# Mixture of experts on one core: the first group of eight experts dispatched by one-hot matmuls instead of a gather

### Which function is being tuned?

```python
def _L0_ffn_ref(x, gate_w, gate_b, w1, w2, w3, ws1, ws2, ws3):   # E = 64, K = 6, CAP = 64
    scores = jax.nn.softmax(xf @ gate_w.T, axis=-1)
    _, idx = jax.lax.top_k(scores + gate_b, K)
    weights = jnp.take_along_axis(scores, idx, axis=1) * ROUTE_SCALE
    ...
    xb = jnp.zeros((E, CAP, D), xf.dtype).at[se, pos].set(xf[tok], mode='drop')
    h = jax.nn.silu(jnp.einsum('ecd,eid->eci', xb, w1)) * jnp.einsum('ecd,eid->eci', xb, w3)
    yb = jnp.einsum('eci,edi->ecd', h, w2)
    ...
    y = jnp.zeros_like(xf).at[tok].add(contrib * wf[:, None])
    z = jax.nn.silu(xf @ ws1.T) * (xf @ ws3.T) @ ws2.T
    return (y + z).reshape(shape)

x = x + _L0_xattn_ref(_layernorm(x), ctx_768, ...)    # attention, one head
x = x + _L0_ffn_ref(_layernorm(x), ...)               # the mixture above
x = x + _L1_xattn_ref(_layernorm(x), ctx_768, ...)    # attention, 16 heads
x = x + _L1_ffn_ref(_layernorm(x), ...)               # 8 experts, two chosen
```

### What was edited?

The rows of group 0 are no longer gathered. ScalarE and GpSimd split the normalised rows into three bf16 parts whose sum is the row (high, middle, low), in the buffer `parts` that earlier held the parts of the keys; TensorE multiplies each part with group 0's one-hots, 24 matmuls of 128x512 that add up in one bank, in three pieces between the slot numbers of groups 0 and 1. Groups 1 to 7 are gathered as before. Around it the order moves: the third block of the shared expert goes ahead of the second half of the gate's ranks, the fourth behind group 0's hidden matmuls; the first two products of the shared expert go from VectorE to GpSimd; slot numbers are made two groups ahead in the loop, not three. Semaphores `k1_hi` and so on, now used by the rows too, are renamed to `part_hi` and so on.

```diff
+
+        def row_part(part, h2):
+
+            return parts[:, part, half(h2)].rearrange("p (c d) -> p c d", c=4)
+
+        def numbers_bank(g):
+            return bank[2 if g else 7]
...
+            def rows_rest(h2):
+                pool.wait_ge(part_hi, 2 + h2 + 1)
+                pool.tensor_tensor(out=xg[:, h2, :, :], in0=xn[:, 4 * h2:4 * h2 + 4, :],
+                                   in1=row_part(0, h2), op=ALU.subtract).then_inc(part_res, 1)
+
+            def rows_low(h2):
+                pool.wait_ge(part_mid, 2 + h2 + 1)
+                pool.tensor_tensor(out=row_part(2, h2), in0=xg[:, h2, :, :], in1=row_part(1, h2),
+                                   op=ALU.subtract).then_inc(part_lo, 1)
+
+            rows_rest(0)
+            rows_low(0)
             for h2 in range(2):
                 cs = slice(4 * h2, 4 * h2 + 4)
+                if h2 == 1:
+                    rows_rest(1)
                 pool.wait_ge(g_score, h2 + 1)
                 chained(pool.tensor_copy(sparts[:, cs, :, 0], score[:, cs, :]))
                 chained(pool.tensor_tensor(out=sres[:, cs, :], in0=score[:, cs, :],
@@ -524,9 +545,16 @@
                 pool.tensor_tensor(out=sparts[:, cs, :, 2], in0=sres[:, cs, :],
                                    in1=sparts[:, cs, :, 1], op=ALU.subtract).then_inc(g_parts, 1)
             pool.wait_ge(g_parts, 2)
+            rows_low(1)
+            for i in range(2):
+                ih, h2 = SH_PARTS[i]
+                pool.wait_ge(sh_sil, i + 1)
+                pool.tensor_tensor(out=hs[ih][:, half(h2)], in0=hs[ih][:, half(h2)],
+                                   in1=shared_silu(i), op=ALU.mult).then_inc(sh_sb, 1)
+            pool.wait_ge(part_lo, 4)
 
             pool.wait_ge(xn_out, 32)
-            for g in range(NG):
+            for g in range(1, NG):
                 pool.wait_ge(e_id, g + 1)
                 if g >= 2:
...
+            def rows_high(h2):
+                a.wait_ge(ln_out, 3 + h2)
+                a.copy(row_part(0, h2), xn[:, 4 * h2:4 * h2 + 4, :]).then_inc(part_hi, 1)
+
+            def rows_middle(h2):
+                a.wait_ge(part_res, 2 + h2 + 1)
+                a.copy(row_part(1, h2), xg[:, h2, :, :]).then_inc(part_mid, 1)
+
+            a.wait_ge(kd_out, 48)
+            rows_high(0)
             for h2 in range(2):
                 if h2 == 1:
                     normalised_rows(1)
+                    rows_high(1)
                     norm_transposed(3)
                 a.wait_ge(g_sub, h2 + 1)
                 a.activation(score[:, 4 * h2:4 * h2 + 4, :],
                              ra[:, h2 * 256:(h2 + 1) * 256].rearrange("p (c e) -> p c e", c=4),
                              ACT.Exp).then_inc(g_exp, 1)
-            for i in range(4):
-                shared_activation(i)
+                if h2 == 0:
+                    rows_middle(0)
+            shared_activation(0)
+            shared_activation(1)
+            rows_middle(1)
+            shared_activation(2)
 
             def gathered(g):
                 a.wait_ge(e_xgT, g + 1)
@@ -686,14 +729,21 @@
                                  bank[5 + p2][:, 0:2 * SI].rearrange(
                                      "p (j i) -> p j i", j=2)[:, :, 0:I0],
                                  ACT.Silu).then_inc(e_sil, 1)
-                last_onehot(g)
+                if g == 0:
+                    shared_activation(3)
+                else:
+                    last_onehot(g)
                 a.wait_ge(e_gTp, g + 1)
                 a.copy(gT[:, :, :], bank[4][0:I0, :].rearrange(
                     "p (j s) -> p j s", j=NPAIR)).then_inc(e_gT, 1)
-                if g + 1 < NG:
+                if g == 0:
+                    last_onehot(0)
+                elif g + 1 < NG:
                     gathered(g + 1)
                 a.wait_ge(e_Y, g + 1)
                 a.copy(yh, bank[7][:, :].rearrange("p (j d) -> p j d", j=NPAIR)).then_inc(e_yh, 1)
+                if g == 0:
+                    gathered(1)
 
...
@@ -915,9 +965,9 @@
             gate_ranks(0)
             pe.wait_ge(x1_sb, NC)
             shared_hidden(1)
-            gate_ranks(1)
             pe.wait_ge(sh_sil, 1)
             shared_hidden(2)
+            gate_ranks(1)
 
...
@@ -951,14 +1001,26 @@
             def slot_numbers(g):
 
                 pe.wait_ge(e_P, NC * (g + 1))
-                if g >= 1:
+                if g >= 2:
                     pe.wait_ge(e_id, g)
                 for j in range(NPAIR):
                     for c in range(NC):
-                        ins = mm(bank[2][:, 2 * NW * j:2 * NW * (j + 1)], onehot(g, c, j),
+                        ins = mm(numbers_bank(g)[:, 2 * NW * j:2 * NW * (j + 1)], onehot(g, c, j),
                                  sparts[:, c, g * GE + 2 * j:g * GE + 2 * j + 2, :].rearrange(
                                      "p e k -> p (e k)"), start=(c == 0), stop=(c == NC - 1))
                 ins.then_inc(e_W, 1)
+
+            def dispatched(first, n):
+
+                pe.wait_ge(part_lo, 2 + first // 4 + 1)
+                pe.wait_ge(e_P, first + n)
+                for part in range(3):
+                    for c in range(first, first + n):
+                        ins = mm(bank[3][:, :], parts[:, part, chunk(c)],
+                                 onehots[0][:, c * GS:(c + 1) * GS],
+                                 start=(part == 0 and c == 0), stop=(part == 2 and c == NC - 1))
+                if first + n == NC:
+                    ins.then_inc(e_xgT, 1)
 
             def hidden(g):
                 pe.wait_ge(e_xb, g + 1)
@@ -990,24 +1052,30 @@
                 ins.then_inc(e_Y, 1)
 
 
+            dispatched(0, 4)
             pe.wait_ge(g_parts, 2)
             slot_numbers(0)
+            dispatched(4, 2)
+            slot_numbers(1)
+            dispatched(6, 2)
+
+            pe.wait_ge(sh_sb, 3)
+            hidden(0)
             pe.wait_ge(sh_sil, 2)
             shared_hidden(3)
-            slot_numbers(1)
-            gathered_transposes(0)
+            hidden_transposes(0)
+            outputs(0)
+            pe.wait_ge(sh_sb, 4)
+            pe.wait_ge(ld_small, 64)
+            shared_outputs(0)
+            gathered_transposes(1)
             slot_numbers(2)
-            pe.wait_ge(sh_sb, 4)
-            for g in range(NG):
+            shared_outputs(1)
+            for g in range(1, NG):
                 hidden(g)
-                if g + 3 < NG:
-                    slot_numbers(g + 3)
-                if g >= 1:
-                    combine(g - 1)
-                else:
-                    pe.wait_ge(ld_small, 64)
-                    shared_outputs(0)
-                    shared_outputs(1)
+                if g + 2 < NG:
+                    slot_numbers(g + 2)
+                combine(g - 1)
                 hidden_transposes(g)
                 if g + 1 < NG:
...
+                if g == 2:
+                    v.wait_ge(e_xgT, 1)
...
             dispatch(0, range(4, 8))
             dispatch(1, range(0, 4))
+            dispatch(1, range(4, 8))
             slot_values(0)
-            dispatch(1, range(4, 8))
-            for i in range(2):
-                shared_product(i)
             slot_values(1)
-            for i in range(2, 4):
-                shared_product(i)
-            dispatch(2)
-            slot_values(2)
-            dispatch(3)
-            v.wait_ge(c_iota, 1)
-            for g in range(NG):
+            shared_product(2)
+
+            def gated_values(g):
                 v.wait_ge(e_id, g + 1)
 
...
+
+            def outputs_low(g):
                 v.wait_ge(e_yh, g + 1)
                 v.tensor_tensor(out=yl, in0=bank[7][:, :].rearrange("p (j d) -> p j d", j=NPAIR),
                                 in1=yh.bitcast(F32), op=ALU.subtract).then_inc(e_yl, 1)
+
+            v.wait_ge(c_iota, 1)
+            slot_onehots(0)
+            gated_values(0)
+            shared_product(3)
+            dispatch(2)
+            outputs_low(0)
+            slot_values(2)
+            dispatch(3)
+            for g in range(1, NG):
+                gated_values(g)
+                if g + 2 < NG:
+                    slot_values(g + 2)
+                slot_onehots(g)
+                if g + 3 < NG:
+                    dispatch(g + 3)
+                outputs_low(g)
```

More of the change, by code:

```diff
@@ L248, in build @@
         k0_ps, k0_sb, v0_ps, v0_sb = sem("k0_ps"), sem("k0_sb"), sem("v0_ps"), sem("v0_sb")
-        k1_ps, k1_hi, k1_res, k1_mid, k1_lo = (
-            sem("k1_ps"), sem("k1_hi"), sem("k1_res"), sem("k1_mid"), sem("k1_lo"))
+        k1_ps, part_hi, part_res, part_mid, part_lo = (
+            sem("k1_ps"), sem("part_hi"), sem("part_res"), sem("part_mid"), sem("part_lo"))
         v1_ps, v1_sb, kd_out, ks_in = sem("v1_ps"), sem("v1_sb"), sem("kd_out"), sem("ks_in")
@@ L358, in _ @@
                 group_weights(g)
-            sp.wait_ge(k1_hi, 2)
-            sp.wait_ge(k1_mid, 2)
-            sp.wait_ge(k1_lo, 2)
```

(25 more changed lines are left out.)

### What does the profiler show before the change?

How to read it: one execution, slowest core, us unless ns; L and a number is a source line. 1 busy time by engine, 2 the same in 40 slices (tenths; PEclk the granted TensorE clock), 3 DMA queues, 4 the chain that set the end, 5 groups by cost and what they waited for, 6 DMA issues and landing times.

```text
span 335.9 us, 5707 instructions
## 1 busy us (share of the span) xinstructions
PE 286.3 (85%) x2004; PEld 192.4 (57%) x2004; DVE 243.3 (72%) x578; ACT 193.7 (58%) x353; POOL 117.2 (35%) x143
## 2 busy tenths in 40 slices
PE   1996848099999988846999999999989999999994
PEld 0575523068887866611354545456657777777772
DVE  2567798387886444649877777646798798899777
ACT  1364241035555555223378667869777888888871
POOL 6865273875544400230533110101026345325000
PEclk9999698589999999965599999999999999999998
DMA  7926485277897895763260000400001210000002
GB/s 203 322 80 227 100 168 89 33 43 118 197 177 148 166 184 107 183 152 100 67 175 17 3 1 3 129 1 0 2 0 62 64 63 0 3 0 0 0 2 63
DMA packets 17745, 29.04 MB, mean 86 GB/s; under 512 B 2652, under 2 KB 10228, under 8 KB 17461
## 3 DMA queue, kind: packets, MB, share of 16 engines
q1 hardware_dynamic: 15411, 25.47, 27.8%
q0 software_dynamic: 1024, 2.10, 8.6%
q10 hardware_dynamic: 1282, 1.12, 1.4%
HBM read 21.14 MB, written 5.24 MB: 79 GB/s over the span
## 4 chain that ended last, share of the span: by engine, by line
PE 59%; DVE 15%; issue 11%; ACT 5%; DMA 5%; POOL 4%; ACTq 0%; DVEq 0%; POOLq 0%
PE bank L785 55%; POOL xg L534 3%; DVE score L1619 2%; DMA packc<-in_packc 2%; DMA big<-q_parts 1%; DMA xg<-normalised,slot_token 1%; DVE xn L1284 1%; POOL rstd L484 1%; PE bank L1116 1%; ACT pbuf L779 1%; ACT frbuf L775 1%; DMA q_parts<-parts 1%; ACT gT L691 1%; DVE pbuf L1406 1%; PE bank L979 1%
## 5 line engine op out<-in xcount | busy, mean ns | idle before, releaser
L785 PE MATMUL bank<-frbuf,splits 128*128 128x512 f32 x384 | 95.8, 399 | 1.3 <-DVE frbuf L1665 0.9
L785 PEld LDWEIGHTS bank<-frbuf,splits 128*128 128x128 f32 x384 | 69.7, 188 | 21.5 <-issue 5.3
L1665 DVE TENSOR_TENSOR frbuf<-pbuf,frbuf 128x512 fp32r<-128x512 f32 x64 | 52.5, 829 | 12.0 <-ACT pbuf L779 11.5
L1619 DVE TENSOR_REDUCE score<-bank 128x2 f32<-128x512 f32 x64 | 42.1, 687 | 13.4 <-PE bank L785 12.7
L775 ACT ACTIVATE frbuf<-bank,biases 128x512 fp32r<-128x512 f32 x64 | 44.2, 691 | 13.2 <-PE bank L785 9.8
L751 ACT ACTIVATE pbuf<-bank 128x512 f32<-128x512 f32 x64 | 37.1, 598 | 16.0 <-PE bank L785 15.6
L534 POOL DMA_INDIRECT xg<-normalised,slot_token x32 | 36.2, 1130 | 27.2 <-PE bank L931 14.4
L779 ACT ACTIVATE pbuf<-bank,biases 128x512 f32<-128x512 f32 x64 | 43.7, 684 | 0.0
L785 PE MATMUL bank<-ks,big 128*128 128x256 bf16 x128 | 29.5, 322 | 5.4 <-DVE score L1619 3.7
L484 POOL TENSOR_TENSOR rstd<-veps,mhalf 128x4 f32<-128x4 f32 (+1 forms) x10 | 9.4, 941 | 61.9 <-DVE veps L1276 59.8
L564 POOL CAST splits<-ew 128x512 fp32r<-128x512 f32 x16 | 13.1, 820 | 45.8 <-PE bank L785 45.8
(11 more groups left out here) (195 smaller groups left out, 478.9 us busy)
## 6 DMA issues: line engine op xcount, KB each, us to landing
big<-in_w SPq DMA_DIRECT2D x8, 704.0 KB, 7.4
ew<-in_ew SPq DMA_DIRECT2D x16, 256.0 KB, 3.7
big<-in_w SPq DMA_DIRECT2D x8, 384.0 KB, 9.3
ks<-k_parts SPq DMA_DIRECT2D x2, 1024.0 KB, 10.2
big<-ks SPq DMA_DIRECT2D x8, 256.0 KB, 5.0
big<-q_parts SPq DMA_DIRECT2D x8, 256.0 KB, 4.0
k_parts<-parts SPq DMA_DIRECT2D x2, 768.0 KB, 6.2
q_parts<-parts SPq DMA_DIRECT2D x8, 192.0 KB, 2.4
```

The source lines that it names most:

```text
L785: return pe.matmul(out_, lhsT, rhs, start=start, stop=stop, skip_group_check=True)
L1619: v.tensor_reduce(nm1[:, c, 2 * hp:2 * hp + 2], bank[m % 2][:, :].rearrange("p (h k) -> p h k", h=2), X, ALU.max, negate=True).then_inc(a_ ...
L1665: v.tensor_tensor(out=actl[:, n % NA, :], in0=act[:, n % 4, :], in1=acth[:, n % NA, :].bitcast(F32), op=ALU.subtract).then_inc(f_lo, 1)
```

### How fast was the old version?

| what | value |
|---|---|
| median of 3 runs | 338.09 us (336.38 to 341.76) |
| the profiled execution: its own time | 337.93 us |
| the profiled execution: its span in the trace | 335.9 us |
| mean granted clock of TensorE | 0.93 |
| TensorE (PE) busy | 286.3 us, 85% |
| VectorE (DVE) busy | 243.3 us, 72% |
| ScalarE (ACT) busy | 193.7 us, 58% |
| GpSimd (POOL) busy | 117.2 us, 35% |

### Faster or slower?

Run time went up by 3.6%.

| kernel | median, us | against the kernel before, 95% interval |
|---|---|---|
| before | 339.88 (336.38 to 341.92, 10 runs) | 1 |
| changed | 349.72 (348.10 to 354.20, 10 runs) | 1.036 [1.032, 1.040] |

The change makes the kernel slower, by 9.8 us between the medians. The profiled execution of the changed kernel took 350.21 us, its span is 348.2 us (before 335.9). The traced execution of the kernel before was one of its quicker ones, so the traces differ by 12.3 us where the medians differ by 9.8.

A forecast was written before the change was run, and what follows sets the result against it. The prediction took TensorE to bound the mixture's steady part. Group 1's hidden matmuls starting 6 us earlier, less one slot-number block of 1.0 us, gave 5 us off 338.09: 333.0 us, range 329.5 to 338.0.

The forecast's parts named there:

- the last of the sum: Mixture behind group 1's start: one slot-number block more, 1.0 us; then TensorE's full steps run as before.
- The start of group 1: Group 1's hidden matmuls on TensorE: start near 72 us instead of 77.85, 6 us earlier.
- how it might end slower: Splits delay the gate, TensorE at half clock through the dispatch (12 us, not 6), group 1's gather holds everything: 342 us.
- the dispatch: Group 0's rows made by 24 added TensorE matmuls, 0.25 us each, 6.0 us, nearly all where TensorE idled.
- Group 0: Front of the mixture: rows copied near 60 us, group 0's hidden matmuls start 8 us earlier than 68.25.
- The gain itself: Whole kernel: 5 us off 338.09, giving 333.0 us.

### Why was the prediction wrong?

**What the measured loss is.** The main cause is the part of the change that makes slot numbers, and with them row indices, two groups ahead in the loop instead of three. It took the gathers' lead, the time between a gather's start and TensorE's need for its rows. The kernel before with that one part alone rose from 340.2 to 345.7 us. The changed kernel with its true indices made three groups ahead again, and the first wait for rows put behind other work, fell from 349.7 to 341.7 us, and that reordering alone had left it at 349.0.

The changed kernel's lag against the kernel before is 12.8 us at group 7 in the traces. Of that, 7.3 us came from group 4 on, behind late rows, about what making the indices sooner gave back; 5.5 stood at group 2 already, from the wait for the rows of group 1, whose indices are made ahead of the loop. With each gather given the indices of the group before, so that the same gathers start one group sooner and nothing else moves, the changed kernel fell to 334.9 us. That cured both: in the traces 7.7 us had come back by group 2 and 15.3 by group 7.

In the kernel before, the gathers of groups 3 to 7 started when TensorE's transposes freed one of two buffers, group 4's at 85.48 us for transposes at 100.27: 14.8 us of lead. In the changed kernel all seven waited for their indices. Group 4's could start only at 95.07 us, TensorE was free for its rows at 105.92, and they came at 109.31: 10.9 us of lead for a gather of 14.2. For groups 6 and 7 the lead was 10.9 and 10.6 us, and the gathers took 11.5 and 12.0. With the earlier indices group 4 had 14.8 us again, and no group's rows were waited for.

The timeline of that stretch in the changed kernel (L562 are the gather's issues, SPq rows the load of a later group's weights):

```profile
95.07 1.22 POOL L562 DMA_INDIRECT xg<-normalised,slot_token  x1 [4.21 <-DVE slot_token L1496]
...
99.65 0.33 SPq L344 DMA_DIRECT2D big<-in_w  x1
...
100.12 0.95 POOL L562 DMA_INDIRECT xg<-normalised,slot_token  x1 [0.30 <-issue]
...
105.32 0.60 PE L1041 MATMUL bank<-ident,gv 128*88 128x128 f32 x4
...
109.31 1.11 PE L981 MATMUL bank<-ident,xg 128*128 128x128 f32 x4 [3.39 <-DMA xg<-normalised,slot_token]
```

Beside it ran a load of 1.1 MB of weights (704 and 384 KB), which starts at 99.65, ahead of the gather's last issue. Without the loads of the later groups' weights the changed kernel took 342.1 us, 7.6 less, and a gather's DMA took at most 5.6 us from issue to landing, where it took up to 9.2 with them. The Trainium skill, DMA: Bandwidth & Descriptors, section "Issuing engines are not separate DMA queues", says that DMAs started from ScalarE, SyncE or GpSimd run on the same 16 DMA engines and interleave; this case agrees, with those two numbers.

**The step that failed** is the last of the sum: that behind the start of group 1 only one slot-number block was added, 1.0 us, and TensorE's full steps then ran as before. The slot numbers were counted as TensorE's work and not as what starts the next gather. The steps from group 1 on took 11.4, 8.0, 12.7, 9.3, 8.6 and 8.5 us where the kernel before had 8.0, 8.1, 8.1, 8.0, 7.3 and 8.4 (from the start of one group's hidden matmuls to the next's); that lost 10.7 us behind group 1: 3.4 at half clock behind group 1's own wait, and 7.3 from group 4 on, behind rows that came late.

**The start of group 1** was put near 72 us, 6 us sooner than before; it came at 79.97. Three sizes were off. Its indices came at 61.5 us, not 58.4. From there to the transposes it took 13.0 us, not 11.4, of which TensorE waited 4.09. From the transposes to the hidden matmuls it took 5.5 us, where the sum left about 2.2: a slot-number block and the second shared output stood between, at half clock. The prediction put no price on the clock in its sum, only in the sentence on how it might end slower (342 us), where it was to fall in the dispatch and group 1's gather was to hold everything. The gather did hold, but not it alone. In the profiled execution the dispatch ran at full clock (5.2 us; 6.0 were predicted) and the clock fell ahead of it and behind the waits. In the traces of four altered kernels (without gathers, with earlier indices, without later weights, three groups ahead) the last six dispatch matmuls took 2.1 to 2.5 us, where six at full clock took 1.46, so there that fear was in part right.

**Group 0** was right in direction and mis-sized: 5.3 us sooner, where 8 were predicted. The second half of the gate's ranks now stands behind a block of the shared expert that took 3.72 us at half clock, from 49.10 to 52.82 us; VectorE's normalisation, beside a GpSimd subtraction that the change added, took 2.01 us instead of 1.11.

**The gain itself** is near what was predicted only where the gathers are out of the way. Without gathers, or with earlier indices, the changed kernel is 4.0 and 4.7 us below the kernel before (5 was predicted). Both compute on other rows, and the second starts gathers sooner than true indices allow, so no run shows a correct kernel that keeps the gain. With the true indices made three groups ahead again the kernel took 341.7 us against 340.2: the loss is gone, the gain is not there. Of the 6.7 us between its profiled execution and that of the run with earlier indices, 5.5 are there by the start of group 2's hidden matmuls (89.28 us against 83.76), at half clock behind two short waits that this order of the work brought in. That is read off one trace each and not shown.

**The clock.** The hidden matmuls of the changed kernel show its two levels, 2.4 and 1.2 GHz: 1.36 to 1.41 us and 2.56 to 2.62 us for the same 16 records. It stood at the lower level after the idle stretch of 4.09 us and again after that of 3.39 us. The Trainium skill, TensorE: Matmul & The Clock Gate, section "What's actually happening", says that the chip gates the clock to half when TensorE has been idle and that there are only these two levels; the trace agrees. So such a wait cost its own length and then about as much again: behind the 4.09 us, the second shared output, the hidden matmuls and the add-back took 1.8, 1.2 and 2.1 us longer than at full clock (3.96 for 2.1; 2.62 for 1.4; 5.98 for 3.9). Not every wait did: behind those of 0.66 and 1.35 us the hidden matmuls took 1.37 and 1.36, and with ready work put ahead of the first wait for rows, those behind a wait of 3.05 us took 1.36.

### What carries over to other kernels?

When an order of work is changed, ask of each block not only what it takes on its own engine but which transfer it starts, and compare that transfer's longest time under load (14.2 us for group 4 here) with the lead that is left (10.9). A wait taken away at the front is worth nothing if the same transfers come back onto the path one group later. The sum of the waits does not tell the loss: it was 10.2 us before and 9.5 after, and yet the kernel lost 9.8 us. It had the dispatch on top, and half clock behind two of its waits for rows, where the kernel before had it behind one.

### What was not expected of the hardware?

A gather's issue on GpSimd, 0.94 us alone, can be held until a one-hot comparison on VectorE has ended. Ten issues of the changed kernel met the comparison L1476. Six ended 0.8 us behind its end, whether they had begun 0.22 us ahead of it or 1.2 us into it; the other four, which had begun 0.13 us ahead of it, took 1.02 us and were not held. In the timeline below the comparison runs to 88.79: the issue that started at 86.39 is done at 87.41, and the one that started at 87.72 ends at 89.62.

```profile
86.39 1.02 POOL L562 DMA_INDIRECT xg<-normalised,slot_token  x1 [0.30 <-issue]
86.52 2.27 DVE L1476 TENSOR_TENSOR pbuf<-rk,iota_s 128x4096 bf16<-128x4096 bf16 x1
87.72 1.90 POOL L562 DMA_INDIRECT xg<-normalised,slot_token  x1 [0.30 <-issue]
...
89.92 0.94 POOL L562 DMA_INDIRECT xg<-normalised,slot_token  x1 [0.30 <-issue]
```

At 67.27 us an issue that began 0.22 us ahead of the comparison took 3.32; why that one was held and the four others were not is open. The Trainium skill, SBUF — State Buffer, section "Who interferes with whom", says that a VectorE instruction with two inputs in SBUF contends with a GpSimd instruction that reads SBUF, and infers that such a `tensor_tensor` nevertheless leaves the making of a DMA's descriptors alone. L1476 is a `tensor_tensor` of two bf16 inputs in SBUF. Here six issues, which read their indices from SBUF, waited for its end; whether the read or the descriptors had to wait, no run here shows.
